# Splitting the last product of a Strassen-like output pair by sample, and moving one residual subtraction behind the first weight bound

**Trace summary.** One profiled execution on the slowest core, in us unless ns is written; L12 is line 12 of the kernel. 1 busy time (PEld: TensorE's weight loads), 2 busy tenths in 40 slices (PEclk: granted clock), 3 DMA queues, 4 the chain that ended last, 5 costly groups with the idle time before them and its releaser, 6 DMA issues.

```text
span 215.7 us, 4758 instructions; the slowest of 8 cores (214.1 to 215.7 us)
## 1 busy us (share of the span) xinstructions
PE 204.7 (95%) x1865; PEld 168.5 (78%) x1865; DVE 181.8 (84%) x383; ACT 151.8 (70%) x219; POOL 27.7 (13%) x39
## 2 busy tenths in 40 slices
PE   2897889999999999999999999999999999999993
PEld 2786879989899889998544444788888888888882
DVE  6559999999999879998799988799989989990154
ACT  2558989999997997380267699899569968911400
POOL 4000008870000000000004004101000300200300
PEclk9999999999999999999999999999999999999999
DMA  6999996259666300634535985997583540171152
GB/s 120 295 313 334 329 317 205 64 198 334 185 235 223 141 3 0 242 68 182 162 133 164 264 201 113 227 268 136 132 264 138 63 132 3 6 144 49 8 92 97
DMA packets 11493, 35.53 MB, mean 165 GB/s; under 512 B 1584, under 2 KB 2096, under 8 KB 9328
## 3 DMA queue, kind: packets, MB, share of 16 engines
q1 hardware_dynamic: 9216, 30.47, 44.2%
q0 software_dynamic: 2256, 4.76, 13.4%
HBM read 27.36 MB, written 7.86 MB: 163 GB/s over the span
## 4 chain that ended last, share of the span: by engine, by line
PE 85%; DVE 7%; DMA 3%; issue 2%; ACT 1%; SPq 0%; DVEq 0%; ACTq 0%
PE Y L1371 13%; PE Y L1375 13%; PE Y L1390 13%; PE C L1285 7%; PE Y L1454 6%; PE Y L1452 6%; PE Y L1453 6%; PE C L1452 3%; PE C L1454 3%; PE C L1453 3%; PE C L1309 3%; DMA xf<-xc 3%; PE C L1401 2%; PE Z L1454 2%; PE Z L1453 2%
## 5 line engine op out<-in xcount | busy, mean ns | idle before, releaser
L1371 PE MATMUL Y<-h,W 128*128 128x256 f16 (+1 forms) x208 | 55.3, 297 | 0.0
L1375 PE MATMUL Y<-h,W 128*128 128x256 f16 (+1 forms) x208 | 55.3, 297 | 0.0
L522 ACT ACTIVATE junk<-raw 128x2048 bf16<-128x2048 f32 x16 | 30.5, 1908 | 1.3 <-DMA raw<-wt 1.1
L496 POOL DMA_DIRECT2D out<-T x14 | 12.1, 864 | 144.7 <-ACT T L598 133.8
L1285 PE MATMUL C<-T,xh 128*128 128x256 f16 (+1 forms) x336 | 29.1, 246 | 1.5 <-ACT xh L546 0.9
L1390 PE MATMUL Y<-h,W 128*128 128x256 f16 (+1 forms) x208 | 29.9, 297 | 0.0
L1285 PEld LDWEIGHTS C<-T,xh 128*128 128x128 f16 x336 | 26.2, 98 | 3.9 <-issue 1.2
L1454 PE MATMUL Y<-xf,W 128*128 128x256 f16 x96 | 26.2, 273 | 0.0
L1452 PE MATMUL Y<-xf,W 128*128 128x256 f16 x96 | 26.2, 273 | 0.0
L1453 PE MATMUL Y<-xf,W 128*128 128x256 f16 x96 | 26.2, 272 | 0.0
L1390 PEld LDWEIGHTS Y<-h,W 128*128 128x128 f16 x208 | 20.0, 98 | 7.4
(11 more groups left out here) (193 smaller groups left out, 456.5 us busy)
## 6 DMA issues: line engine op xcount, KB each, us to landing
raw<-wt SPq DMA_DIRECT2D x16, 1024.0 KB, 7.5
xres<-xr SPq DMA_DIRECT2D x16, 256.0 KB, 5.3
out<-xres SPq DMA_DIRECT2D x15, 256.0 KB, 3.2
xf<-xc SPq DMA_DIRECT2D x7, 516.0 KB, 11.4
out<-T POOLq DMA_DIRECT2D x14, 256.0 KB, 6.0
T<-tconv SPq DMA_DIRECT2D x2, 384.0 KB, 7.5
xf<-xc SPq DMA_DIRECT2D x2, 258.0 KB, 6.8
out<-xres SPq DMA_DIRECT2D x2, 128.0 KB, 1.8
```

Of the source, the lines that this page charges most:

```text
L522: nc.scalar.activation(junk[:, 0:n], x, ACT.Abs, scale=times, accum_out=col).then_inc(x_sum, 1)
L1371: nc.tensor.matmul(o, w0, hh, start=kb == 0, stop=False)
L1375: nc.tensor.matmul(o, w1, hh, start=False, stop=False)
```

**Timings so far.**

| what | value |
|---|---|
| time, median of 3 runs | 218.42 us (216.94 to 218.56) |
| the profiled execution: its own time | 217.55 us |
| the profiled execution: span, slowest core (of 8: 214.1 to 215.7) | 215.7 us |
| TensorE (PE) busy | 204.7 us, 95% of the span |
| VectorE (DVE) busy | 181.8 us, 84% |
| ScalarE (ACT) busy | 151.8 us, 70% |
| chain that ended last | PE 85%, DVE 7%, DMA 3%, issue 2%, ACT 1% |
| stores `out<-xres` of half a block | 2, 128 KB each, 1.8 us from issue to landing |

**Computes.**

```python
def cond(x, c, weight, c_weight, bias):
    out = lax.conv_general_dilated(x, weight, window_strides=(1,), padding=[(4, 4)],
                                   dimension_numbers=('NCH', 'OIH', 'NCH'), feature_group_count=4)
    ctx = jnp.einsum('nd,od->no', c, c_weight)
    return out + ctx[:, :, None] + bias[None, :, None]

def ffn(x, W_base, b_base, lora_A, lora_B, router_W, router_b, domain_prior, active):
    y = jnp.einsum('bth,oh->bto', x, W_base) + b_base
    z = jnp.einsum('bth,erh->bter', x, lora_A[active])
    contribs = jnp.einsum('bter,eor->bteo', z, lora_B[active]) * 2.0
    logits = (jnp.einsum('bth,eh->bte', x, router_W) + router_b)[..., active]
    alpha = jax.nn.softmax(jnp.log(domain_prior[active] + 1e-12) + logits, axis=-1)
    return y + jnp.einsum('bteo,bte->bto', contribs, alpha)

x + ffn(cond(x, cond_128, cond_weight, c_weight, bias), ...)
```

**Change tried.** In the last pair, product A22 is done in four parts, one for each sample. Each part is 24 matmuls of 64 columns. Part 0 goes on in the bank that already holds the sums; parts 1 to 3 each start in a bank of their own, and VectorE adds the older sums of samples 1 to 3 to `xres` before (`take_sum`). The right halves, both LoRA sums of the last pair and both `yinv` are done by VectorE ahead of A22 or beside it. After each part VectorE adds one sample's left 64 columns, and that sample's 64 KB are stored: samples 0 and 2 from the sync engine's queue, 1 and 3 from ScalarE's. In the first stage, `low_h(2)` moves from before `spread_w(0)` to behind `low_x(6)` in VectorE's order.

```diff
@@ -243,6 +243,7 @@
         p_done = sem("p_done")
         copied = sem("copied")
         joined = sem("joined")
+        sum_taken = sem("sum_taken")
         lora_in = [sem(f"lora_in{s}") for s in range(LT)]
         l_added = sem("l_added")
         z_ready = sem("z_ready")
@@ -322,6 +323,11 @@
         def region(j, k):
 
             return quadrant({S1: C[:, 3, :], S4: C[:, 3, :], A12: Z}.get(k, Y[(NU + j) % 2]))
+
+        def last_part(t):
+
+            bank_ = (region(NPAIR - 1, A22), quadrant(C[:, 3, :]), quadrant(Z), quadrant(Y[(NU + NPAIR) % 2]))[t]
+            return bank_[:, t, :]
 
         def sums_of(key):
             first, n = COLUMNS[key]
@@ -441,11 +447,11 @@
                 store(b)
             s = (NOB - 1) % NX
             sp.wait_ge(l_added, len(ADDED))
-            for i, ts in enumerate((LOW, HIGH)):
-                sp.wait_ge(y_free, LAST[NOB - 1] + 1 + i)
-                sp.dma_start(out[rows(NOB - 1), of(ts)], xres[:, s, of(ts)]).then_inc(stored[s], 16)
+            for t in range(0, NT, 2):
+                sp.wait_ge(y_free, LAST[NOB - 1] + 1 + t)
+                sp.dma_start(out[rows(NOB - 1), of((t, t + 1))], xres[:, s, of((t, t + 1))]).then_inc(stored[s], 16)
             for s in range(NX):
-                sp.wait_ge(stored[s], 16 * (NOB // NX + (s == NX - 1)))
+                sp.wait_ge(stored[s], 16 * (NOB // NX + (NT - 1) * (s == NX - 1)))
 
         @block.gpsimd
         def _(pool):
@@ -755,6 +761,11 @@
                 if n + 1 < NPAIR:
                     for b in pair_of(n + 1):
                         sum_w(b)
+            s = (NOB - 1) % NX
+            act.wait_ge(l_added, len(ADDED))
+            for t in range(1, NT, 2):
+                act.wait_ge(y_free, LAST[NOB - 1] + 1 + t)
+                act.dma_start(out[rows(NOB - 1), of((t, t + 1))], xres[:, s, of((t, t + 1))]).then_inc(stored[s], 16)
 
         @block.vector
         def _(dve):
@@ -916,7 +927,8 @@
 
             def leave_pair(b):
                 j, second = divmod(b - NB, 2)
-                undo_pair(b)
+                if j < NPAIR - 1:
+                    undo_pair(b)
                 dve.wait_ge(joined, 3 * j + (2 if second else 3))
                 if second:
                     dve.wait_ge(copied, 4 * j + 4)
@@ -926,20 +938,28 @@
                                                          in1=xres[:, b % NX, cols], op0=ALU.mult, op1=ALU.add)
                 ins.then_inc(y_free, 1)
 
-            def leave_last(c):
-
-                b, j = NOB - 1, NPAIR - 1
-                if c:
-                    undo_pair(b)
-                    dve.wait_ge(joined, 3 * j + 2)
-                else:
-                    dve.wait_ge(p_done, NPROD * j + A22 + 1)
+            def add_last(t, part_, c):
+
+                b = NOB - 1
+                cols = slice(t * P + c, t * P + c + HC)
+                return nc.vector.scalar_tensor_tensor(out=xres[:, b % NX, cols], in0=part_, scalar=yinv[:, b, t:t + 1],
+                                                      in1=xres[:, b % NX, cols], op0=ALU.mult, op1=ALU.add)
+
+            def take_sum():
+
+                dve.wait_ge(p_done, NPROD * (NPAIR - 1) + S3 + 1)
+                for t in range(1, NT):
+                    ins = add_last(t, region(NPAIR - 1, A22)[:, t, :], 0)
+                ins.then_inc(sum_taken, 1)
+
+            def leave_right():
+                dve.wait_ge(joined, 3 * (NPAIR - 1) + 2)
                 for t in range(NT):
-                    cols = slice(t * P + c, t * P + c + HC)
-                    ins = nc.vector.scalar_tensor_tensor(out=xres[:, b % NX, cols], in0=cx[:, 1, t, HC:P] if c else region(j, A22)[:, t, :],
-                                                         scalar=yinv[:, b, t:t + 1], in1=xres[:, b % NX, cols], op0=ALU.mult, op1=ALU.add)
-                    if not c and t % 2:
-                        ins.then_inc(y_free, 1)
+                    add_last(t, cx[:, 1, t, HC:P], HC)
+
+            def leave_left(t):
+                dve.wait_ge(p_done, NPROD * (NPAIR - 1) + A22 + 1 + t)
+                add_last(t, last_part(t), 0).then_inc(y_free, 1)
 
             def leave(u):
                 b, ts = UNITS[u]
@@ -1127,10 +1147,10 @@
             scale_x("s2")
             stage(3)
             low_x(5)
-            low_h(2)
             spread_w(0)
             stage(4)
             low_x(6)
+            low_h(2)
             scale_w(0)
             spread_w(1)
             low_h(3)
@@ -1237,21 +1257,23 @@
                 if n < NPAIR:
                     low_p(n, S3)
                 else:
-                    add_lora(ADDED[0])
+                    for b in ADDED:
+                        add_lora(b)
+                        undo_pair(b)
                 join(j, S3)
                 if n < NPAIR:
                     low_p(n, A12)
                 else:
-                    add_lora(ADDED[1])
+                    take_sum()
+                    leave_right()
                 join(j, A12)
                 leave_pair(pair_of(j)[0])
-                if n == NPAIR:
-                    leave_last(HC)
                 if n < NPAIR:
                     low_p(n, A22)
                 if n + 1 < NPAIR:
                     spread_w(NB + 2 * (n + 1))
-            leave_last(0)
+            for t in range(NT):
+                leave_left(t)
 
         @block.tensor
         def _(pe):
@@ -1410,6 +1432,22 @@
             def h_block(part_, r, half, c):
                 return h16[:, part_, half * HKB + r, :, c:c + HC]
 
+            def last_product(no):
+
+                pe.wait_ge(sum_taken, 1)
+                for t in range(NT):
+                    if t == 2:
+                        pe.wait_ge(joined, 3 * NPAIR)
+                    if t == 3:
+                        pe.wait_ge(copied, 4 * (NPAIR - 1))
+                    for r in range(R):
+                        high, low = (t_half(T4, n)[:, t, r * HC:(r + 1) * HC] for n in range(2))
+                        w0, w1 = (w16(no, n)[:, r * P:(r + 1) * P] for n in range(2))
+                        nc.tensor.matmul(last_part(t), w0, high, start=t > 0 and r == 0, stop=False, skip_group_check=t == 0)
+                        nc.tensor.matmul(last_part(t), w1, high, start=False, stop=False, skip_group_check=t == 0)
+                        mp = nc.tensor.matmul(last_part(t), w0, low, start=False, stop=r == R - 1, skip_group_check=t == 0)
+                    mp.then_inc(p_done, 1)
+
             def product(j, k):
 
                 no = half_no(j, k)
@@ -1440,6 +1478,9 @@
                 t = {S1: T1, S2: T2, S3: T3, A22: T4}.get(k)
                 if t is not None:
                     pe.wait_ge(tt_lo, t + 1)
+                if j == NPAIR - 1 and k == A22:
+                    last_product(no)
+                    return
                 o = region(j, k)
                 first = k in (A11, S1, A12)
                 for r in range(R):
```

**Outcome.** Change in run time: -0.52%.

The kernel after takes 216.32 us (median of 21 runs, 215.75 to 217.58). The kernel before, run beside it on the same chips, takes 217.96 us (median of 21 runs, 216.62 to 218.56 but for one of 253.27 us). The ratio of their times is 0.9948, with a 95% interval of 0.993 to 0.9966, so 0.7 to 1.5 us less, with 1.1 us as the middle; it leaves out the run of 253.27 us, which fell in a slower state of the chip. Without that run the means are 216.55 and 217.74 us, 1.19 us apart; the medians of all runs lie further apart, 1.64 us. The forecast was 0.2 us less.

The account below looks back on a forecast made before the run. The prediction took unbroken TensorE work, then VectorE's additions and the last store, to bound the end, and VectorE's gapless work the front. It summed 218.4 - 0.2 (end) - 0.05 (front) to about 218.2 us, range 217.0 to 219.5 us.

Parts of the forecast that it names:

- the sum for the end: At the program's end, later TensorE, fewer additions behind it and a cheaper last store together: -0.2 us, give or take 0.4.
- TensorE ends 0.3 to 0.7 us later: Last product: 96 matmuls of 64 columns at 0.030 to 0.034 us take 2.9 to 3.3 us instead of 2.6 us.
- The rival: Last product: unbroken narrow load-and-matmul pairs take 0.06 us each, product 5.8 us, kernel about 221.3 us; slower by over 1%: 0.09.
- One addition in place of four: Behind the last product, one VectorE addition of about 0.21 us is left instead of 0.85 us, giving back 0.6 us.
- The last store: At the end, it starts when its data is ready in both versions; half the bytes and a second queue may save 0.1 us.
- The first weight bound: At the front, 0.73 us of TensorE idle time goes, but TensorE waits as much later for VectorE: gain 0 to 0.1 us.
- The level of the forecast: The time of the kernel before, 218.4 us, from which the forecast subtracted its gains.

**Why the prediction was wrong.**

The time is 216.32 us, below the range (217.0 to 219.5 us), and the gain is 1.1 us (0.7 to 1.5 us) where 0.2 us was forecast. The main cause of the gain is the end of the program, where the product is split by sample, so that three of the four additions run beside it and the last store leaves sooner. From the last matmul of product A12, the last but one, to the end it takes 5.94 us in place of 6.63 us (medians of the 8 cores; single cores take 6.60 to 6.82 us before and 5.83 to 6.04 us after), and 5.93 us when only the end of the kernel is changed. The forecast had the right mechanism at both places, and the sum for the end, -0.2 us, is the step that failed: it is -0.69 us, outside the 0.4 us that were allowed on either side. The product's cost was set too high, a wait was left out and the last store's gain was set too low, all to the same side:

- **TensorE ends 0.3 to 0.7 us later** was forecast for 96 matmuls of 64 columns at 0.030 to 0.034 us. They came 0.029 us apart, and the product ended 0.26 us later, 0.24 us less than the middle of the forecast. The rival, that each weight load would show when no wide matmul stands between (0.06 us a pair, 221.3 us in all), did not come: an unbroken row of narrow matmuls hides its loads as well as the mixed one did. Its price was added up wrongly as well: with a product of 5.8 us in place of 2.6 us and the forecast's own 0.6 and 0.1 us given back it is 218.4 + 3.2 - 0.6 - 0.1 = 220.9 us. The Trainium skill, TensorE: Matmul & The Clock Gate, section Back-to-back issue gap, has a formula for the gap of a single matmul at full clock, from which an estimate for 64 columns is 64 / 2.4 + 2.5 = 29 ns; the 0.029 us of the trace, at a granted clock of 1.00, agree with that. The same section has it that this formula under-counts at small widths in a row of load and matmul pairs; for this row of pairs the trace does not bear that out.
- **The wait from the last matmul to VectorE** was left out of the sum. From the start of that matmul it fell from 0.39 us to 0.23 us, which gives back 0.16 us. The shorter record of a narrow last matmul (0.19 us for 64 columns, 0.27 us for 256) accounts for half of it; why the other half went is open.
- **One addition in place of four** was forecast at 0.6 us; it is 0.57 us (0.28 for 0.85 us). This term was right in size, though the addition that is left lasts 0.28 us and not the 0.21 us that the forecast took for it.
- **The last store** was given 0.1 us, and it was to start when its data is ready in both kernels. It gave 0.22 us: from the end of the last addition to the end of the span it is 2.77 us before and 2.54 us after, both rounded. In medians of 8 cores the store starts 0.03 us after its data in place of 0.07 us, its issue takes 0.34 us in place of 0.42 us, and from the end of the issue to the end of the span it is 2.17 us in place of 2.27 us. With the product split and all four stores on the sync engine the stretch is 2.87 us, as four issues of 0.46 us stand in a row. With the product left in one piece and four stores on both queues it is 2.69 us. So four stores give the full 0.22 us only with the second queue and the split product together. The split product with two half stores was not run.

The sum of the four is +0.26 - 0.16 - 0.57 - 0.22 = -0.69 us, which is the stretch's own change.

**The first weight bound** (a small TensorE matmul that spreads a scale), where moving the subtraction removes an idle time of TensorE, was forecast to give 0 to 0.1 us, as VectorE works without a gap up to the second unit, and that held. With the subtraction moved alone, the first weight bound comes 0.9 us sooner, TensorE then waits 0.65 us or more for VectorE at the second unit's second half, and the stretch from the bound before it, that of sample 1, to the end of VectorE's work for that half takes 19.27 us against 19.26 us. It is the difference between removing an idle time and removing the work that sets the end of a stage.

**What stays open.** From the bound of sample 1 on, the two kernels differ by 0.69 us, while the interval of the times begins at 0.7 us with its middle at 1.1 us, and the medians lie 1.64 us apart. No run here shows that the rest belongs to the change. The time is that of the slowest core, and the slowest core is what scatters: over the 21 runs of the kernel after, the middle core's span stays between 213.25 and 213.85 us, and the slowest core's goes from 213.8 to 215.6 us. The times of both kernels fall into two groups: 5 runs at 216.6 to 216.9 us and 15 at 217.5 to 218.6 us before, 13 at 215.8 to 216.5 us and 8 at 216.7 to 217.6 us after. So a part of the difference is that the lower group came more often after, and whether the change does that or chance is open. In the two profiled executions the slowest cores are 1.38 us apart: 0.71 us of it lie at the end, and 0.74 us before the bound of sample 1, ahead of every instruction that the change touches. In six more traces, some of kernels with the old end and some with the new, that point comes at 25.2 to 25.6 us in the median of the cores and at 26.0 to 27.9 us on the latest core, in no order that follows the change. The timed runs of each half alone, with intervals of 0.6 to 0.8% in width, can't decide it. Their cores with the same mean clock (0.948 to 0.950) have a median span of 224.5 us before, 223.8 us with the end alone and 224.6 us with the moved subtraction alone, which speaks for the end alone.

The level of the forecast was off too: it was laid on the 218.42 us of three runs, and 21 runs of the kernel before gave 217.96 us. This made 0.46 us of the miss. Without it, the time would have stood 0.2 us below the range.

**What to carry to other kernels.**

At the end of a kernel the chain is last matmul, read-out, store. The read-out shrinks with the last piece of work (0.85 to 0.28 us here), the landing of the store hardly does (2.27 us behind the issue for two samples, 2.17 us for one). Cutting the last product into parts that each end a piece of the output moves all read-outs but one beside it, and costs little where narrow matmuls hide their weight loads, as they did here (0.26 us for 72 more of them). Count the issue time of a store (0.4 us here) against the spacing of the pieces: with pieces 0.19 us apart four stores gained only 0.07 us over two. Before moving work out of an idle time's way, follow the engine that caused it up to the next point where the waiting engine needs it: if it is busy without a gap until then, the idle time only changes its place.

**What the runs showed of the hardware that was not expected.**

- 96 matmuls of 64 columns, each with a weight load of 128 x 128 of its own, came 0.029 us apart at a granted clock of 1.00, though a load's record lasts 0.10 us.
- VectorE began 0.23 us after the start of a last matmul of 64 columns and 0.39 us after one of 256.
- A store's issue took 0.33 to 0.46 us on its queue: 0.33 or 0.34 us where no other issue stood beside or right before it, and more otherwise. Two queues issue side by side, as at 210.79 and 210.81 us in the kernel after, with 0.38 us each.
